# A down factor folded on GpSimd, cross attention scores from four strips, and new orders on every engine

**Trace summary.** One profiled execution on the slowest core, in us unless ns is written; L12 is line 12 of the kernel. 1 busy time (PEld: TensorE's weight loads), 2 busy tenths in 40 slices (PEclk: granted clock), 3 DMA queues, 4 the chain that ended last, 5 costly groups with the idle time before them and its releaser, 6 DMA issues.

```text
span 222.5 us, 3891 instructions; the slowest of 8 cores (218.1 to 222.5 us)
## 1 busy us (share of the span) xinstructions
PE 193.8 (87%) x1454; PEld 124.4 (56%) x1454; DVE 111.8 (50%) x255; ACT 89.1 (40%) x181; POOL 66.9 (30%) x63
## 2 busy tenths in 40 slices
PE   7869999980349999999999999999999999775683
PEld 2645675660245655655669759755656565442442
DVE  3323547494003667580745146564717036799930
ACT  3511422240102643448365487524373767421101
POOL 3200399824600073839296310000000000008600
PEclk9957999997556999999999999999999999999589
DMA  6999999317930000095000000000000000000000
GB/s 139 296 330 343 313 338 358 118 18 149 171 43 0 1 0 3 3 134 54 4 3 0 3 0 0 0 4 1 3 0 0 3 0 3 3 0 0 0 21 21
DMA packets 5713, 16.03 MB, mean 72 GB/s; under 512 B 640, under 2 KB 4288, under 8 KB 5056
## 3 DMA queue, kind: packets, MB, share of 16 engines
q1 hardware_dynamic: 5552, 15.52, 26.6%
q10 hardware_dynamic: 144, 0.27, 0.4%
HBM read 12.41 MB, written 0.23 MB: 57 GB/s over the span
## 4 chain that ended last, share of the span: by engine, by line
PE 76%; DVE 7%; DMA 6%; issue 5%; SPq 3%; ACT 2%; ACTq 0%; DVEq 0%
PE PS L386 6%; PE PS L312 6%; PE PS L434 6%; PE PS L410 5%; PE PS L303 5%; PE PS L613 5%; DMA pk_ctx<-ctx 4%; PE PS L678 4%; PE PS L516 3%; PE PS L527 3%; PE PS L480 3%; SPq L1746 3%; PE PS L505 2%; PE PS L407 2%; PE PS L447 2%
## 5 line engine op out<-in xcount | busy, mean ns | idle before, releaser
L966 ACT ACTIVATE PT<-PS 125x896 f32<-125x896 f32 (+1 forms) x32 | 28.9, 916 | 24.1 <-PE PS L410 13.1
L1324 DVE TENSOR_REDUCE negmax<-PS 112x2 f32<-112x224 f32 (+1 forms) x32 | 19.3, 658 | 11.3 <-PE PS L386 11.3
L266 POOL TENSOR_TENSOR K<-K,V 112x352 f32<-112x352 f32 x3 | 2.7, 887 | 69.6 <-DVE V L1419 69.6
L1677 POOL TENSOR_TENSOR pk_xown<-pk_xown 128x704 f32<-128x704 f32 x6 | 10.0, 1672 | 36.8 <-DVE pk_xown L1447 36.8
L386 PE MATMUL PS<-K,Q 64*112 64x487 f32 x64 | 16.3, 618 | 0.0
L434 PE MATMUL PS<-PT,V 125*32 125x112 f32 (+1 forms) x512 | 15.6, 262 | 0.3 <-ACT PT L966 0.3
L434 PEld LDWEIGHTS PS<-PT,V 125*32 125x32 f32 (+1 forms) x512 | 11.7, 109 | 6.2 <-issue 4.1
L410 PE MATMUL PS<-Q,K 64*125 64x448 f32 (+1 forms) x64 | 14.6, 536 | 0.0
L917 ACT ACTIVATE pk_down<-PS 128x512 f32<-128x512 f32 x10 | 5.7, 594 | 17.0 <-PE PS L505 14.4
L505 PE MATMUL PS<-pk_down,d_lowA 128*128 128x256 f32 x16 | 5.2, 466 | 8.2 <-DMA pk_down<-pk_down 8.2
L1332 DVE CAST shiftb<-PS 128x112 bf16<-128x112 f32 x4 | 1.1, 274 | 21.4 <-PE PS L397 21.4
(11 more groups left out here) (207 smaller groups left out, 406.2 us busy)
## 6 DMA issues: line engine op xcount, KB each, us to landing
pk_up<-up SPq DMA_DIRECT2D x1, 2164.0 KB, 20.6
pk_down<-down SPq DMA_DIRECT2D x1, 2144.0 KB, 26.5
pk_fp<-fp SPq DMA_DIRECT2D x1, 2112.0 KB, 35.7
pk_down<-pk_down SPq DMA_DIRECT2D x16, 128.0 KB, 3.8
pk_xown<-xown SPq DMA_DIRECT2D x1, 1282.0 KB, 14.5
pk_up<-f_g SPq DMA_DIRECT2D x8, 128.5 KB, 4.4
pk_rope<-rope SPq DMA_DIRECT2D x1, 1024.0 KB, 30.1
pk_cross<-cross SPq DMA_DIRECT2D x1, 768.0 KB, 28.1
```

The lines of the kernel that those rows point to most:

```text
L966: act.activation(PT[0:n, slot], PS[0:n, bk.at(name):bk.at(name) + NS, 0:R * T], ACT.Exp).then_inc(*bk.read(name))
L1324: last = v.tensor_reduce(negmax[:, b, :, at], PS[0:T, bank:bank + NS, lo:hi], AX.X, ALU.max, negate=True)
```

**Starting point.**

| what | value |
| --- | --- |
| time, median of 3 runs | 224.38 us (223.29 to 225.74) |
| the profiled execution, its own time | 224.25 us |
| its span, slowest core (core 5) | 222.5 us |
| span of the other cores | 218.1 to 220.7 us |
| busy: PE, VectorE, ScalarE, GpSimd | 193.8, 111.8, 89.1, 66.9 us |

**Reference program.**

```python
def butterfly(y, weights, dim):            # weights (10, 512, 2, 2)
    for stage in range(weights.shape[0]):
        s = 2 ** stage
        yr = y.reshape(*lead, dim // (2 * s), 2, s)
        a, b = yr[..., 0, :], yr[..., 1, :]
        w = weights[stage].reshape(dim // (2 * s), s, 2, 2)
        y = stack([w00 * a + w01 * b, w10 * a + w11 * b])
h = butterfly(x @ W_exp + b_exp, up_weights, 1024)
h = butterfly(gelu(h + up_bias), down_weights, 1024)
y = h @ W_con + b_con + down_bias
x = x + L0_attn(ln(x)); x = x + L0_xattn(ln(x), ctx); x = x + L0_ffn(ln(x))
x = x + L1_attn(ln(x)); x = x + L1_xattn(ln(x), ctx); x = x + L1_ffn(ln(x))
```

**Modification.**

1. `unfold_down`, its four copies on ScalarE, `high_blocks` for the down factor and the first of its two relays go. W_con arrives in natural order, and the three high stages are multiplied into it on GpSimd by a new `fold_down`, four operations a stage: two of 128x1024 and one of 128x2048 that multiply by a broadcast weight, and an addition of 128x2048. The matmuls of the low blocks, under the same name `fold_down` on TensorE, wait for all twelve, and then follow the relay back and `f_contract` as before.
2. `x_scores` makes four heads a call, one in each of four strips of 32 partitions, into 4 banks: 8 calls of 4 matmuls. `x_maxima` reduces 4 banks at a time, 8 calls of 2 reductions.
3. The lists of all engines are in another order.

```diff
-            def x_scores(b, m, r, bank):
+            def x_scores(b, m, e, bank):
...
-                take(f"x_d{b}{m}{r}", bank, 2)
-                for i in range(NS):
-                    last = pe.matmul(PS[0:T, bank + i, 0:T + TC], Q[strip(i), b, m, r, :], K[strip(i), b, m, :], start=True, stop=True)
+                take(f"x_d{b}{m}{e}", bank, 4)
+                for i in range(4):
+                    last = pe.matmul(PS[0:T, bank + i, 0:T + TC], Q[pair(i), b, m, 2 * (i % 2) + e, :], K[pair(i), b, m, :], start=True, stop=True)
...
             def fold_down(j, bank):
-                pe.wait_ge(s("d_moved"), 16 * NHT)
-                pe.wait_ge(s("d_low"), LOW - 1)
+                pe.wait_ge(s("d_folded"), 4 * HIGH)
...
+            def fold_down(j, part):
+                step = 1 << (HIGH - 1 - j)
+                old, new = (d_wcon, d_w1) if j % 2 == 0 else (d_w1, d_wcon)
...
+                if part < 2:
...
+                    gp.tensor_tensor(split(d_part)[:, :, part], split(old)[:, :, 1 - part], split(weight(1))[:, :, part], ALU.mult).then_inc(s("d_folded"), 1)
+                elif part == 2:
...
+                    gp.tensor_tensor(new[:], old[:], weight(0), ALU.mult).then_inc(s("d_folded"), 1)
+                else:
+                    gp.wait_ge(s("d_folded"), 4 * j + 3)
+                    gp.tensor_tensor(new[:], new[:], d_part, ALU.add).then_inc(s("d_folded"), 1)
```

More of the change, by code:

```diff
@@ L755, in tensor @@
[L755 to L768, removed]
@@ L814, in tensor @@
[L814 to L818, removed]
[L819 to L820 removed]
+            output("x", 1, x_wo, 3)
+            context_keys("c", c_wk, 1, 1, 0)
+            context_values("c", c_wv, 1, 2, 3)
+            turn_gate_up(0, 1, 1)
+            turn_gate_up(1, 1, 7)
+            turn_tokens("r", 3, 0, 6)
+            c_key_squares(1, 0, 4)
+            r_values(0, 1)
@@ L821, in tensor @@
+            turn_tokens("f", 2, 1, 4)
+            r_project(0, 5)
+            f_expand(1, 0, 1)
+            f_expand(1, 1, 5)
+            turn_gate_up(1, 2, 1)
+            turn_gate_up(0, 2, 4)
+            r_turn(0, 1, 3)
+            r_turn(0, 0, 2)
+            f_contract(1, 0, 6)
             f_contract(1, 1, 0)
-            r_scores(0, 0, 6)
-            r_scores(0, 1, 2)
-            r_values(0, 0)
+            r_scores(0, 0, 4)
+            r_scores(0, 1, 6)
+            c_key_squares(1, 1, 1)
@@ L1492, in vector @@
-            a_add(0)
-            norm_sums(1, 0, bk.done("a_o0"))
+            norm_sums(1, 0, bk.done("a_o0"))
+            a_denominators(1)
+            context_values("x", 1, 0)
+            context_values("x", 0, 2)
+            a_turned(1)
+            norm(1, 0)
+            context_values("x", 1, 1)
+            x_queries(0, 0)
+            x_queries(0, 1)
+            context_values("x", 1, 2)
+            x_maxima(0, 0, 0)
+            context_values("x", 0, 1)
             a_add(1)
@@ L1527, in vector @@
-            m_scales(3)
-            x_maxima(1, 1, 2)
-            m_powers(2)
-            x_maxima(1, 0, 3)
-            x_maxima(1, 1, 0)
+            shifts("x", 0)
+            x_maxima(1, 0, 1)
+            x_queries(1, 1)
+            m_scales(0)
+            x_maxima(1, 1, 0)
+            m_scales(1)
+            x_maxima(1, 1, 1)
+            unfold_bias()
+            x_maxima(1, 0, 0)
+            m_powers(0)
             shifts("x", 1)
-            m_scales(4)
+            c_keys(0, 0)
@@ L1819, in low_indices, with path_indices @@
         yield k, pair, row, column
-def high_indices(up):
+def path_indices():
     row, u, other = np.arange(128)[:, None, None], np.arange(NHT)[None, :, None], np.arange(NHT)[None, None, :]
-    new, old = (other, row // 16) if up else (row // 16, other)
+    new, old = other, row // 16
     p = row % 16 * NHT + u
@@ L1830, in high_indices @@
         yield k, (i >> (k + 1) << k) + (i & ((1 << k) - 1)), (new >> j) & 1, (old >> j) & 1
+def high_indices():
+    p, t = np.arange(128)[:, None], np.arange(NHT)[None, :]
+    for k in range(LOW, NST):
+        i = t * 128 + p
+        pair, bit = (i >> (k + 1) << k) + (i & ((1 << k) - 1)), (i >> k) & 1
+        yield k, pair, bit, bit
+        yield k, pair, 1 - bit, bit
 def kernel(**inputs):
```

637 lines of the change are left out of this document (307 added, 330 removed).

**Predicted.** PE was bound, with a hole from about 49 us: 12.9 us idle behind two relays in one DMA queue, then half clock. From 222.5, -27.0 removed and +4.2, +7, +1.5, +1.7, +1.0, -2.5 gave 208.4 span, 210 us executed; range 201 to 218.

**Effect.** The edit saved 4.8% of the run time.

The kernel after takes **214.96 us** (median, 211.99 to 218.59), the kernel before on the same chip 224.94 us (223.29 to 225.74): the ratio is 0.952, with a 95% interval of 0.940 to 0.964. The forecast was 210.0 us, in a range of 201 to 218. So the direction and the range held, and the gain was 10.0 us where 14 were forecast. In the profiled execution of the kernel after, cores 0, 2 and 6 are longer than the others at a lower clock; so I read core 5 (span 210.7 us) and set it beside core 7 of before (218.7 us).

The account below looks back on a forecast made before the run.

Parts of the forecast that it names:

- (d): `x_scores` on PE: four strips stream together, a call costs 0.95 us, -6.5 us in all.
- (e): VectorE's maxima: PE waits 1.5 us at `turn_maxima`, 0.4, 1.2 and 1.1 us after it, +4.2 us.
- (f): GpSimd's fold: 12.9 us a stage, from 41 to 82-88 us, costing PE 0 (2 at most); relay back also 0.
- (g): VectorE operations held until GpSimd's end during the fold, in turn holding PE: +7 us, range 0 to 10.
- (h): Half clock on PE once, after a bare hold of 3.6 us: +1.5 us, range 0 to 4.
- (i): Later stages: 3.7 us of PE fillers moved forward bare some latency, +1.7 us; `m_weights` holds in rotated attention, +1.0.
- (j): Last stage: PE takes batch 0's halves as they come, -2.5 us, a part maybe lost to the clock.
- Rival A: VectorE's holds during the fold are mild: 201.7 us without (g) and (h); chance 0.22.
- B: Rival: the four strips of `x_scores` don't overlap, +6.5 us, 213 to 217 us; chance 0.10.
- C: Rival: GpSimd's fold is late, ending at 88 to 90; PE stands 4 to 7 us more, 214 to 217; chance 0.12.
- E: Rival: slower than before, GpSimd's broadcast multiply costs far more an element; at 4.5 ns, 227 us or more; chance 0.05.
- D: Rival: fold in time, but copies, relay and `f_contract` meet a full ScalarE list: +8, 218 us; chance 0.06.

Follow-up runs that it names:

- the short kernel: The kernel after with each GpSimd operation of the fold cut in four or eight pieces: 209.63 us, ratio 0.938.
- the two kernels that take them away: The kernel after with the fold's GpSimd operations cut in pieces (209.63 us), and the kernel after with the fold left out (209.25 us).
- the experiment: The kernel after with the last stage in the order of before, both turns ahead of `m_down`: 214.17 us, ratio 0.967.

**Why the forecast was 5 us too low.**

(a) **The hole**, (c) **the unfolding**: as forecast, -12.9 and -3.5 (-3.8 by the groups). (b) The half clock behind the hole is gone too (-4.1).

(d) **The scores.** From start to start a call takes 1.02 us at full clock (49.63 to 50.65 in the short kernel), against 0.95 forecast. Eight calls: -5.9 for -6.5. The estimate of 1.15 from the 3.07 times of the Trainium skill, TensorE: Matmul & The Clock Gate, Part 3, is somewhat too high for this case: the trace agrees that four strips overlap, and shows 0.88 x 4 / 1.02 = 3.45 times.

(e) **The maxima**: 1.45 for 1.5, the bias 0.42 once nothing holds it, 1.17 and 0.23 behind the exponentials. Together 3.3 for 4.2. The reductions are 1.71 and 0.62 us, as worked out.

(f) **The fold** began at 40.54 (41), a stage took 3.75 + 3.61 + 4.6 = 12.0 us (12.9), and it ended at 77.94, before the 82 to 88 forecast. It costs PE no wait at `fold_down`, as said; PE came there at 94.43, which is the 86 of (f) with the 8.5 of (g) and (h) on top. The relay was put at 0, with 10.7 us of work to hide 9 to 10; it waited 1.73 us. From the first issue (100.4) to its reader it took 11.2. Removing the wait was worth 0.7 to 1.1 us. A cover equal to the thing covered is no cover.

(g) **The lock**: right in mechanism, and in its place (`shifts("x", 0)`), too large in size. Of the 7 us, 2.1 stand bare on PE (2.54 less 0.42); the other holds fall on VectorE where PE has other work. The Trainium skill, SBUF — State Buffer, section on the two separate sides, calls the lock exclusive for a whole instruction; the trace agrees: held operations end 0.04 to 0.5 us after GpSimd's, the longest after 2.88 us.

(h) **The half clock**: mis-sized the other way. Forecast +1.5, measured 3.7 up to 58.8 us. PE is at the lower level once more from 63.8 to 68.4 us, with no bare wait ahead of it but 0.23 (`weighted` x32 in 1.72 instead of 0.98); the short kernel does the same work in 8.06 us instead of 9.60, so this is 1.5 more. (g) and (h) together were put at 8.5. On core 5 they are 7.4 us up to this place; in the time the two kernels that take them away gain 5.8 to 6. Their errors have opposite signs, so that the sum says little for the working.

(i) **The later stages**: the 3.7 us that I saw leave are 2.8 by PE's busy time; nothing of them was won, and PE stands 3.0 us more in the second and third window. The forecast had +1.7 and +1.0; the total fits. But it had not said that the work then stands ahead of `f_contract`: by the groups there, context keys and values of layer 1 +3.3, key squares +1.6, gate and up turns -2.0. This and the waits and half clocks above are why 12.9 + 4.1 + 3.5 + 6.5 us of removed time make the first part only 7.3 us shorter.

(j) **The last stage**, the step that failed: forecast -2.5, "a part may be lost to the clock". Between the two cores it is -1.35, and by the experiment nothing, as the order's 1.5 us were taken back by the clock. On the slowest core of a run it is worse. The kernel after once more, core 4 (213.8 us, the slowest), then core 7 (206.4 us):

```profile
198.54 3.99 PE L673 MATMUL PS<-pk_down,d_lowA 128*112 128x256 f32 x8 [0.85 <-ACT d_lowA L1063]
...
203.72 2.02 PE L673 MATMUL PS<-pk_down,d_lowA 128*112 128x256 f32 x4 [0.62 <-ACT d_lowA L1060]
...
207.34 3.68 PE L673 MATMUL PS<-pk_down,d_lowA 128*112 128x256 f32 x8 [0.85 <-ACT d_lowA L1063]
```

```profile
195.52 2.13 PE L673 MATMUL PS<-pk_down,d_lowA 128*112 128x256 f32 x8 [0.85 <-ACT d_lowA L1063]
...
198.61 1.09 PE L673 MATMUL PS<-pk_down,d_lowA 128*112 128x256 f32 x4 [0.62 <-ACT d_lowA L1060]
...
201.55 2.13 PE L673 MATMUL PS<-pk_down,d_lowA 128*112 128x256 f32 x8 [0.85 <-ACT d_lowA L1063]
```

The waits are the same. From the start of the second product to the end of the last `m_down` core 4 takes 22.7 us, core 7 18.1, and core 5 of before 21.3. So the stage is 3.2 us shorter on one core and 1.4 longer on the core that sets the time, 3.9 worse than forecast.

Added up on core 5: (e) -0.9 and (g) -4.9 came out better than forecast; (d) +0.6, (h) +3.7, the relay +1.7, (i) +0.3 and (j) +1.1 worse. That makes +1.6 of the 2.3 us by which its span (210.7) lies above the forecast one (208.4); 0.7 stay open. The half clock at 13 to 17 us is no part of it: the forecast started from core 5 of before, which has it too.

The rest of the miss lies between core 5 and the slowest core, which took 213.0 and 213.3 us in two of the other executions. The forecast priced a half clock once, for one core. The kernel after has several places where the clock is low on some cores and not on others: the first `f_contract` (5.39 or 3.71 us), `r_project` (2.95 to 3.63, or 1.94) and the last three `m_down`. In the kernel before the first two take 3.62 and 1.88 to 1.97 us, and the last two `m_down` 1.09 and 2.13, on all eight cores; the two `m_down` of the other batch are low there on all of them (4.80 to 5.19 for the twelve records). The kernel without the fold says the same: the forecast less (g) and (h) is a span of 199.9 us, its core 0 takes 201.2, and its slowest core 207.1. Fillers in the last stage took its low clock away on all cores, for a likely 2 to 3 us. For the other places this is read from rows and not shown by a run of its own, and why the clock falls on one core and not on the next, behind equal waits, stays open.

Rival A (201.7) is refuted as a time: even the kernel without any fold takes 209.25. B was refuted by the 8.7 us of L390, C by the early end of the fold, E by 1.76 to 1.85 ns an element. D, the hole that only moves, is there in small: 1.7 us.

**What to carry to other kernels.**

When GpSimd works for long beside VectorE and has time to spare, as here, the length of each instruction decides the cost, not the total: cut long operations as far as GpSimd has time for the extra. PE's waits are priced twice, once as the wait and once by the clock behind it, and here the second part was the larger; short idle times can be filled with matmuls of zeros into a bank that nothing waits for. A saving of PE work is worth nothing while it only lengthens the wait beside it: measure it again once the wait is gone. When the slowest of eight cores is the metric, compare the same rows on all cores: a low clock that each core has only now and then can be on one of them in every run.

**What was not expected.**

- The half clock behind a wait of 2.54 us lasted 9 us (48.4 to 57.5), longer than the wait, and cost 3.7. On core 1, where the wait was 0.16 us, the clock of 44 to 62 us was 0.91 instead of 0.72.
- Behind waits of 0.4 to 1.0 us, in a stage in which PE was busy for 21 of 31 us, the last `m_down` ran in 3.75 instead of 2.13 us on some cores and not on others of the same run.
- The broadcast multiply over 256-wide runs costs GpSimd 1.76 us per 1000 elements, less than the 1.97 that L1674 showed; cut in pieces of 256 it is up to 2.44 (4.99 us for 2048).
- A relay of eight DMAs takes 9.4 to 11.3 us from first issue to reader.
